# Last stage of a language-model tower: the projection dealt by PSUM bank among the feed-forward's products

**Trace summary.** One profiled execution on the slowest core, in us unless ns is written; L12 is line 12 of the kernel. 1 busy time (PEld: TensorE's weight loads), 2 busy tenths in 40 slices (PEclk: granted clock), 3 DMA queues, 4 the chain that ended last, 5 costly groups with the idle time before them and its releaser, 6 DMA issues. The chain is left out here.

```text
span 3653.6 us, 69996 instructions
## 1 busy us (share of the span) xinstructions
PE 3330.3 (91%) x23969; PEld 1934.0 (53%) x23969; DVE 2898.1 (79%) x2810; ACT 2784.4 (76%) x4727; POOL 1569.7 (43%) x1443
## 2 busy tenths in 40 slices
PE   7699999999999999788999999999998999986798
PEld 4333333333333333355766667777676777765554
DVE  2689999799989999255888988898888888897121
ACT  2178888688888888617899989888998898896233
POOL 3100000000000000005898988988888889897000
PEclk9689999799999999889999999999999999999899
DMA  5420220202020200141111111111111111112322
GB/s 171 104 38 5 41 30 14 40 5 39 6 40 5 40 5 7 38 142 36 47 59 59 53 59 47 64 64 59 58 49 58 48 59 59 53 53 81 117 75 81
DMA packets 95178, 192.41 MB, mean 53 GB/s; under 512 B 17856, under 2 KB 32992, under 8 KB 93344
## 3 DMA queue, kind: packets, MB, share of 16 engines
q1 hardware_dynamic: 79440, 170.08, 16.9%
q10 hardware_dynamic: 13904, 14.03, 1.2%
q0 software_dynamic: 1536, 4.20, 0.5%
HBM read 136.63 MB, written 51.12 MB: 51 GB/s over the span
## 5 line engine op out<-in xcount | busy, mean ns | idle before, releaser
L1187 POOL TENSOR_TENSOR m_g<-m_hs,m_cb 128x512 f32<-128x512 f32 x1024 | 1302.1, 1292 | 191.2 <-DVE m_hs L1322 182.1
L575 DVE TENSOR_REDUCE a_mx<-a_ps_m 128x2 f32<-128x1024 f32 x1024 | 1242.0, 1224 | 91.3 <-PE a_ps_m L433 69.0
L551 ACT ACTIVATE a_probs<-a_ps_s 128x512 f32<-128x512 f32 x2048 | 1111.4, 596 | 204.4 <-PE a_ps_s L463 151.4
L1322 DVE TENSOR_TENSOR_SCAN m_hs<-m_da,m_carry,m_ps_x 128x512 f32<-128x512 f32 x768 | 952.9, 1268 | 128.2 <-PE m_ps_x L1211 89.9
L433 PE MATMUL a_ps_m<-a_k,a_q 48*128 48x512 f32 x2048 | 773.0, 470 | 34.5 <-DMA a_q<-q_scr 20.0
L463 PE MATMUL a_ps_s<-a_q,a_k 50*128 50x512 f32 x2048 | 775.7, 459 | 12.7 <-issue 5.6
L1211 PE MATMUL m_ps_x<-m_ident,m_bu 128*128 128x128 f32 x4096 | 640.7, 280 | 106.6 <-DVE m_hs L1322 96.3
L1211 PEld LDWEIGHTS m_ps_x<-m_ident,m_bu 128*128 128x128 f32 x4096 | 490.5, 143 | 442.6 <-issue 331.4
L1282 ACT ACTIVATE m_da<-m_delta,m_a_cur 128x512 f32<-128x512 f32 x1024 | 722.6, 711 | 0.5 <-DVE m_hs L1322 0.4
L1267 ACT ACTIVATE m_bu<-m_dut,m_bt 128x512 f32<-128x512 f32 x896 | 639.2, 714 | 109.9 <-PE m_ps_x L1211 106.8
L470 PE MATMUL a_ps_o<-a_probs,a_v 128*32 128x256 f32 x8192 | 667.7, 398 | 8.7 <-ACT a_o L538 8.2
(11 more groups left out here) (136 smaller groups left out, 2360.0 us busy)
## 6 DMA issues: line engine op xcount, KB each, us to landing
m_cb<-c_scr SPq DMA_DIRECT2D x128, 512.0 KB, 3.6
y_scr<-m_ysb SPq DMA_DIRECT2D x16, 1024.0 KB, 6.7
ffn_y<-y_scr SPq DMA_DIRECT2D x16, 1024.0 KB, 10.2
a_k<-k_scr SPq DMA_DIRECT2D x96, 128.0 KB, 6.7
a_q<-q_scr SPq DMA_DIRECT2D x96, 128.0 KB, 9.0
q_scr<-p_partsq SPq DMA_DIRECT2D x16, 512.0 KB, 3.3
k_scr<-p_partsk SPq DMA_DIRECT2D x16, 512.0 KB, 3.3
m_xn<-xn_scr SPq DMA_DIRECT2D x16, 512.0 KB, 5.0
```

The costliest lines, as they stand in the source:

```text
L551: nc.scalar.activation(probs[:, t % PR, HEADS[j]], turned(i), ACT.Exp, scale=float(DK) ** -0.5).then_inc(exped, 1)
L575: nc.vector.reduce_max(mx[:, i:i + wide], ps_m[:, b:b + wide], AX.X).then_inc(m_maxed, 1)
L1187: nc.gpsimd.tensor_tensor(g[:, t % NG], hs[:, t % NHS], cb[:, quarter % 2, n % CQ], ALU.mult).then_inc(g_ok, 1)
L1322: nc.vector.tensor_tensor_scan(hs[:, t % NHS, rev], da[:, t % NDA, rev], ps_x[:, t % NX, rev], carry[:, n, i:i + 1] if p else 0.0, ALU.mul ...
```

**Timings so far.**

| what | value |
|---|---|
| time before, median of 3 runs (lowest, highest) | 3630.87 us (3621.93, 3643.5) |
| span of the profiled execution | 3653.6 us |
| PE busy, share of the span | 3330.3 us, 91% |
| DVE busy | 2898.1 us, 79% |
| ACT busy | 2784.4 us, 76% |
| POOL busy | 1569.7 us, 43% |
| last stage, from its first DMA issue to the end | about 3368 to 3653.6 us |

**Computes.**

```python
B, S, D, D_INNER, D_FF, RANK = 2, 2048, 256, 512, 1024, 64
h = tok_attention(x)                                   # stage 1 and 2
y_f, y_b = mamba_fwd(layernorm(h)), mamba_bwd(layernorm(h))   # stage 3, each [B, S, 512] before out_w
h = h + y_f @ f_out_w.T + y_b @ b_out_w.T              # last stage: projection
n = (h - mean(h)) / sqrt(var(h) + eps)
P = n @ U1;  G = gelu_tanh(P @ V1 + b1);  Q = G @ U2
out = h + Q @ V2 + b2
```

**Change tried.**

- `project` takes one tile t of 128 tokens. The semaphores `h_ps` and `h_ok` become one for each half (two tiles, one PSUM bank of `ps_h`).
- In chunk n, TensorE projects tiles 2 and 3 of chunk n+1 where the whole block stood, tile 0 of chunk n+2 between the second `up` and the first `down`, and tile 1 of chunk n+2 between the last `up` and the last two `down`s. Ahead of the loop stand all of chunk 0 and tiles 0 and 1 of chunk 1.
- The output product goes to banks 2 and 3 of `ps_g` (`ps_o`), so the second `up` waits for `res_ok`, and the projection doesn't.
- VectorE adds `h` and takes the statistics by halves. The square root stands after the fourth Gelu.
- Stores go from ScalarE's queue to SyncE's, whose program is unrolled; `wo` is loaded from ScalarE's queue. `y` may be loaded three chunks ahead in issue order, into the same two buffers.

```diff
+        ps_o = ps_g[:, 2:4].rearrange("p b (t d) -> p (b t) d", d=D)
...
-        h_ps, h_ok = s_("h_ps"), s_("h_ok")
+        h_ps = [s_("h_ps0"), s_("h_ps1", 2)]
+        h_ok = [s_("h_ok0"), s_("h_ok1")]
+        stat_ok = s_("stat_ok")
...
             def _(sp):
-                for z in range(2):
-                    sp.dma_start(wo[:, z * ND:(z + 1) * ND], ow_t[z]).then_inc(wo_in, 16)
-                for b, c, n, buf in batch_chunks(sp):
-                    sp.wait_ge(h_ps, ONE + n - buf)
-                    sp.wait_ge(hb_ok, ONE + n - buf)
+                def load(n):
+                    b, c, buf = n // NC, n % NC, n % 2
+                    if n >= 2:
+                        sp.wait_ge(h_ps[1], 2 + n - 1)
                     for z in range(2):
                         sp.dma_start(y[:, buf, z * ND:(z + 1) * ND],
...
+                    if n >= 2:
+                        sp.wait_ge(hb_ok, 2 + n - 1)
+                    sp.dma_start(h[:, buf], h_scr[n * 4:n * 4 + 4].rearrange("t p d -> p t d")).then_inc(y_in[buf], 16)
+
+                def store(n):
+                    sp.wait_ge(res_ok, ONE + n + 1)
+                    sp.dma_start(out[n * 4:n * 4 + 4].rearrange("t p d -> p t d"), res[:, n % 2]).then_inc(stored[n % 2], 16)
+
+                for n in range(3):
+                    load(n)
+                for n in range(NCH):
+                    if n + 3 < NCH:
+                        load(n + 3)
+                    store(n)
...
-                def project(n, buf):
-
-                    pe.wait_ge(y_in[buf], ONE + (n - buf) * 24 + 48)
-                    pe.wait_ge(h_ok, ONE + n)
-                    for t in range(4):
-                        for k in range(NY):
-                            last = nc.tensor.matmul(ps_h[:, t], y[:, buf, k, t * P:(t + 1) * P], wo[:, k],
-                                                    start=k == 0, stop=k == NY - 1)
-                    last.then_inc(h_ps, 1)
+                def project(n, buf, t):
+
+                    half = t // 2
+                    if t % 2 == 0:
+                        pe.wait_ge(y_in[buf], ONE + (n - buf) * 24 + 48)
+                        pe.wait_ge(h_ok[half], ONE + n)
+                    for k in range(NY):
+                        last = nc.tensor.matmul(ps_h[:, t], y[:, buf, k, t * P:(t + 1) * P], wo[:, k],
+                                                start=k == 0, stop=k == NY - 1)
+                    if t % 2:
+                        last.then_inc(h_ps[half], 1)
...
-                    if not last_chunk:
-                        pe.wait_ge(res_ok, ONE + n)
-                        project(n + 1, 1 - buf)
+                    if left >= 1:
+                        project(n + 1, 1 - buf, 2)
+                        project(n + 1, 1 - buf, 3)
                     pe.wait_ge(p_ok, ONE + n + 1)
 
                     def up(pair):
 
+                        if pair == 1:
+                            pe.wait_ge(res_ok, ONE + n)
...
                     up(0)
-                    for pair in range(1, NF // 2):
-                        up(pair)
-                        down(pair - 1)
-                    down(NF // 2 - 1).then_inc(q_ps, 1)
-                    if not last_chunk:
+                    up(1)
+                    if left >= 2:
+                        project(n + 2, buf, 0)
+                    down(0)
+                    up(2)
+                    down(1)
+                    up(3)
+                    if left >= 2:
+                        project(n + 2, buf, 1)
+                    down(2)
+                    down(3).then_inc(q_ps, 1)
+                    if left >= 1:
                         transposes(n + 1, 1 - buf)
-                        pe.wait_ge(h_ok, ONE + n + 2)
                     pe.wait_ge(q_ok, ONE + n + 1)
                     for t in range(4):
-                        last = nc.tensor.matmul(ps_h[:, t], qt[:, t * P:(t + 1) * P], wv2[:, :], start=True, stop=True)
+                        last = nc.tensor.matmul(ps_o[:, t], qt[:, t * P:(t + 1) * P], wv2[:, :], start=True, stop=True)
                     last.then_inc(o_ps, 1)
 
                 pe.wait_ge(wo_in, ONE + 2 * 16)
-                project(0, 0)
+                for t in range(4):
+                    project(0, 0, t)
+                for t in range(2):
+                    project(1, 1, t)
...
-                    act.wait_ge(res_ok, ONE + n + 1)
-                    act.dma_start(out[bass.ds(n * 4, 4)].rearrange("t p d -> p t d"), res[:, buf]).then_inc(stored[buf], 16)
-
-                ROOT_AT = 3
+
+                ROOT_AT = 4
+                for z in range(2):
+                    act.dma_start(wo[:, z * ND:(z + 1) * ND], ow_t[z]).then_inc(wo_in, 16)
...
-                def norm(n, buf):
-                    dve.wait_ge(h_ps, ONE + n + 1)
+                def first_half(n, buf):
+                    dve.wait_ge(h_ps[0], ONE + n + 1)
                     dve.wait_ge(y_in[buf], ONE + (n - buf) * 24 + 48)
-                    nc.vector.tensor_tensor(h[:, buf], ps_h[:, :, :], h[:, buf], ALU.add).then_inc(h_ok, 1)
-                    dve.wait_ge(h_ok, ONE + n + 1)
-                    normalize(nc, dve, h[:, buf], stats, mv, std[:, :], rstd[:, :], xn[:, buf], (step, mv_ok, std_ok, xn_ok), n)
+                    nc.vector.tensor_tensor(h[:, buf, 0:2], ps_h[:, 0:2], h[:, buf, 0:2], ALU.add).then_inc(h_ok[0], 1)
+                    dve.wait_ge(h_ok[0], ONE + n + 1)
+                    for t in range(2):
+                        last = nc.vector.bn_stats(stats[:, t], h[:, buf, t])
+                    last.then_inc(stat_ok, 1)
+
+                def second_half(n, buf):
+                    dve.wait_ge(h_ps[1], 2 + n + 1)
+                    nc.vector.tensor_tensor(h[:, buf, 2:4], ps_h[:, 2:4], h[:, buf, 2:4], ALU.add).then_inc(h_ok[1], 1)
...
+                def body(n, buf, left):
+                    if left >= 1:
+                        second_half(n + 1, 1 - buf)
+                    if left >= 2:
+                        first_half(n + 2, buf)
+                    finish(n, buf)
```

More of the change, by code:

```diff
@@ L1381, in mamba_out_and_ffn @@
         g_ps, g_ok, q_ps, q_ok, o_ps = s_("g_ps"), s_("g_ok"), s_("q_ps"), s_("q_ok"), s_("o_ps")
-        hb_ok, res_ok = s_("hb_ok"), s_("res_ok")
+        hb_ok, res_ok = s_("hb_ok", 2), s_("res_ok")
         stored = [s_("stored0"), s_("stored1")]
@@ L1388, in chunks @@
                 for buf in range(2):
-                    body(2 * i + buf, buf, False)
-            body(NCH - 2, 0, False)
-            body(NCH - 1, 1, True)
+                    body(2 * i + buf, buf, 2)
+            body(NCH - 2, 0, 1)
+            body(NCH - 1, 1, 0)
         with nc.Block() as block:
@@ L1395, in _ @@
             def _(sp):
-                for z in range(2):
-                    sp.dma_start(wo[:, z * ND:(z + 1) * ND], ow_t[z]).then_inc(wo_in, 16)
-                for b, c, n, buf in batch_chunks(sp):
-                    sp.wait_ge(h_ps, ONE + n - buf)
-                    sp.wait_ge(hb_ok, ONE + n - buf)
+                def load(n):
+                    b, c, buf = n // NC, n % NC, n % 2
+                    if n >= 2:
+                        sp.wait_ge(h_ps[1], 2 + n - 1)
                     for z in range(2):
                         sp.dma_start(y[:, buf, z * ND:(z + 1) * ND],
-                                     y_scr[z, bass.ds(b, 1), :, bass.ds(c * CH, CH)].rearrange("b (k p) s -> p (b k) s", p=P)
-                                     ).then_inc(y_in[buf], 16)
-                    sp.dma_start(h[:, buf], h_scr[bass.ds(n * 4, 4)].rearrange("t p d -> p t d")).then_inc(y_in[buf], 16)
+                                     y_scr[z, b, :, c * CH:(c + 1) * CH].rearrange("(k p) s -> p k s", p=P)).then_inc(y_in[buf], 16)
+                    if n >= 2:
[10 more added lines that the diff above has]
+                    store(n)
+                for buf in range(2):
+                    sp.wait_ge(stored[buf], ONE + 16 * NCH // 2)
             @block.gpsimd
@@ L1430, in transposes @@
                     last.then_inc(t_ps, 1)
-                def body(n, buf, last_chunk):
+                def body(n, buf, left):
                     pe.wait_ge(t_ok, ONE + n + 1)
@@ L1495, in body @@
                     for m in range(NF):
-                        if m == ROOT_AT and not last_chunk:
+                        if m == ROOT_AT and left >= 1:
                             root(n + 1)
@@ L1522, in _ @@
                 chunks(act, body)
-                for buf in range(2):
-                    act.wait_ge(stored[buf], ONE + 16 * NCH // 2)
             @block.vector
             def _(dve):
-                def norm(n, buf):
-                    dve.wait_ge(h_ps, ONE + n + 1)
+                def first_half(n, buf):
+                    dve.wait_ge(h_ps[0], ONE + n + 1)
                     dve.wait_ge(y_in[buf], ONE + (n - buf) * 24 + 48)
```

(33 more changed lines are left out.)

**Outcome.** Change in run time: -1.5%.

The changed kernel takes 3583.18 us (median of 4 runs, 3574.66 to 3586.07) against 3637.18 us (4 runs, 3621.93 to 3652.4). The ratio is 0.9848, with a 95% interval of 0.9814 to 0.9882: the kernel is faster by 1.5%. The forecast was 3596 us, between 3584 and 3610. The direction held; the time fell 0.8 us under the range.

What follows compares the result with a forecast made beforehand. The prediction took TensorE, with gaps, to bound the last stage. Six chunks' 23 us, the seventh's 2 and the start's 10 sum to 35 us, so 3630.9 - 35 = 3596 us, between 3584 and 3610 us.

Steps and rivals of the forecast that it cites:

- the main mechanism: Last stage: two projection quarters, 3.5 us each, fill TensorE's waits while ScalarE runs the Gelus and the root behind them.
- Steady chunks: Last stage, six chunks with both quarters: 12.22 - 8.3 = 3.9 us plus 0.28, less 0.3: 3.8 us each, 23 us.
- Just ahead of the projection: Steady chunk of the last stage: the 0.28 us wait at the projection was to be won.
- the new seams: Steady chunk of the last stage: new seams were to cost some 0.3 us of the gain.
- strongest way to a slower end: Loads queued between SyncE's stores land late: 7 us at seven projections, 49 us, giving 3645 us; over 0.5% slower, chance 0.02.
- The start: Start of last stage: half the second chunk's projection fills the wait, winning 6.8 us and about 3.5 by clock, 10 us.
- The seventh chunk: Last stage, chunk without dealt quarters: the later root lets both last `up` pairs run ahead of it, about 2 us.

**Why the time fell outside the range, though the main mechanism held.**

**The main cause: TensorE's waits in the last stage, and the low clock that followed them, are gone.** From the first projection to the end the last stage took 266.25 us before and 225.97 us after, 40.3 us less, for the same products. A steady chunk fell from 30.9 us on average to 26.60 us with no idle time on TensorE. TensorE's list of waits in the last stage, after:

```profile
PE ffn_ps_h L1437 <- DMA ffn_h<-h_scr: 25.7, 1, 25.7
PE ffn_ps_pq L1478 <- ACT ffn_hid L1528: 2.5, 4, 1.1
```

Before, the second line was 19.3 us in 18 waits, and there was one of 6.8 us for VectorE's first normalization. The waits in the loop came from ScalarE's square root for the next chunk, which stood between two Gelus and needs another function table, as its timeline before shows:

```profile
3497.50 1.28 ACT L1486 ACT_TABLE_LOAD   x1
3498.80 0.30 ACT L1486 ACTIVATE ffn_std<-ffn_mv,ffn_eps 128x4 f32<-128x4 f32 x1
3499.11 1.28 ACT L1499 ACT_TABLE_LOAD   x1
```

The two quarters of the projection, 3.65 us of TensorE's time each, now stand where TensorE waited for this.

**Steady chunks: right in kind, sized too small.** The prediction said that each of six chunks would win 3.8 us, 23 us in all. They won 26.0 us, 4.3 us each. This term is the step that failed by most. The prediction took the stretch from a chunk's first `up` to its transposes, 12.22 us, and subtracted 8.3 us for its products, the sum of the rows' durations. But rows of back-to-back products overlap: one of 1.08 us is followed by the next after 1.01 us. After the change the same products take 7.93 us of the chunk (15.23 us less two quarters of 3.65 us). So the stretch won 4.29 us and not 3.9 in the chunk that was read. Over the six chunks it took 12.39 us on average before (12.20 to 12.81), since the chunk that was read is one of the short ones here, so it won 4.46 us on average. Just ahead of the projection 0.19 us were won on average where 0.28 were counted, and the new seams cost 0.29 us where 0.3 were.

The cause was misread too, though that cost nothing in the sum. The prediction called the 12.22 us products and waits for ScalarE, and read a pair of `up` that took 2.08 us in place of 1.13 as stretched by such a wait. Four `up` instructions of that pair in the trace before, and then four of the pair ahead of the wait:

```profile
L1450 PE MATMUL ffn_ps_g<-ffn_pt,ffn_v 64*128 64x512 f32 x4 | 2.1, 1138 | 0.0
```

```profile
L1450 PE MATMUL ffn_ps_g<-ffn_pt,ffn_v 64*128 64x512 f32 x4 | 1.1, 641 | 0.0
```

The mean of one is 1138 ns against 641 ns (busy us, mean ns, idle before). The granted clock says why. Views of windows of the kernel before, ahead of TensorE's 2.05 us wait and behind it (PE busy, then PEclk, DMA share, GB/s):

```profile
3497.97:3499.10 1.13, 1.13 (x6) 1.00 0.00 0
3502.16:3504.17 2.01, 2.01 (x7) 0.50 0.41 49
```

So the slow pair ran at 1.2 GHz and the other at 2.4. Since the prediction subtracted products at their full-clock length, the time lost to the clock was in its sum under the wrong name; that this came out whole was luck. The granted clock of the whole stretch of six chunks was 0.94 before and 1.00 after. The kernel before (PE, PEld, DVE, ACT and POOL busy, then PEclk, DMA share, GB/s):

```profile
3432.86:3618.49 185.63, 169.42 (x698) 104.98 (x697) 41.58 (x96) 65.35 (x88) 0.00 (x0) 0.94 0.29 102
```

and the kernel after, four of its chunks:

```profile
3442.00:3548.40 106.40, 106.40 (x465) 68.77 (x464) 28.75 (x68) 42.73 (x58) 0.00 (x0) 1.00 0.28 94
```

The Trainium skill, page "TensorE: Matmul & The Clock Gate", Part 1, states that half rate is the default of the array's clock and that activity releases the full rate; the trace agrees, with 1.00 granted in the busy stretch ahead of the wait and 0.50 behind it. All seven waits of 2.05 us in the kernel before were followed by slow products. So there the wait and the slow products are one cost. How much of it is the clock, one chunk shows in a kernel that differed from before only in loads released a chunk earlier: its clock didn't fall behind the same wait, and it was 1.2 to 1.6 us shorter than its neighbours.

**What each part of the edit gives.** The prediction credited the dealt quarters with the whole gain of a steady chunk, and with the rest of the change in place they do give it: with the root put back behind the third Gelu, and nothing else altered, the steady chunks stayed at 26.60 us. But part of the gain can be had without them. Taken apart from the kernel before in one order, the 40.3 us of the last stage have these layers:

- SyncE's loads, each released when its own buffer is free, took 3.6 us from the last stage and made no measurable difference in the time. Of these, 2.0 us are ahead of the first `up`, where nothing was changed, and nearly all of the rest is in the chunk whose clock stayed up. So they are not shown to be the loads' gain, and each layer is uncertain by about 2 us, as the start spread from 43.6 to 45.5 us over four kernels that have it unchanged.
- With these loads, the root moved behind the fourth Gelu took another 15.3 us (262.69 to 247.38 us). It shortens the waits and keeps the clock up: a steady chunk went from about 30.7 to 28.4 us.
- The sums by halves, the output product's other banks and the stores on SyncE account together for the 2.0 us from there to 245.41 us.
- Dealing the quarters, at the start and in the chunks, took the last 19.4 us: 1.67 us in each of six chunks, 9.4 us at the start.

With quarters dealt the root's place is worth 1.2 us in the last stage, in the seventh chunk, in place of 15.3. So these two remedies overlap, and neither can be priced from the kernel before alone. The dealt quarters were not run without the earlier loads, the other banks and the stores on SyncE, so their gain alone stays open.

**The loads: the danger was named with the wrong sign.** The prediction's strongest way to a slower end was that loads queued between stores on SyncE would come late. They came in time: after the start TensorE waits for none. It was the loads before that were too late. With the later root alone, three of the seven later projections waited 3.1 to 3.2 us for their loads and took 15.6 to 15.8 in place of 14.05 us behind the wait; the kernel was no faster (ratio 1.001, 0.9989 to 1.0031). With each load released when its own buffer is free, the root's gain shows: 0.9952.

**The start: right, a little small.** The prediction had 10 us from the 6.8 us wait and the clock; it was 11.4 us. Its own rows give 3.9 us for the clock where it wrote 3.5. With the early quarters put behind the first transposes the start took 6.6 us more than after: a wait of 5.59 us, 1.8 us of slow products behind it, less the 1.19 us wait for ScalarE's copy of the transposes, which is then filled.

**The seventh chunk: 2.8 us where about 2 was said.** With the root put back, 1.17 us of it was lost though the clock stayed at 1.00, so that much is the shorter wait; the other 1.6 us are the clock, which fell there before and not after.

**The sum and the range.** The parts were said to give 35 us and gave 40.3 us in the last stage. From the prediction's base of 3630.9 us that would be 3590.6 us, inside the range. The measured time is 7.5 us lower still, and that part is not from the last stage: the prediction took the stages ahead as the same from run to run, a term put at nothing. Timed against its own runs of before the kernel won 54 us (43 to 68 us by the interval), 14 us more than the last stage gave. The likeliest account is drift of the stages that the change leaves alone. The stage ahead of the last, the Mamba stage, ended at 3362.3 us in the profiled run of before and at 3329.0 us after, but also at 3332.5 us in the kernel that is before but for the root's place, and at 3311.9 and 3346.2 us in two kernels that differ from one another only by that. The changed kernel with the root put back, 1.2 us longer in its last stage, was 37.7 us faster by the medians of 10 runs against 28 (23 to 46 us by the interval). So the change is worth about 40 us, and the prediction's second fault was a range with its lower end 12 us from the forecast, while the three runs that it had of the kernel before spread over 21.6 us already. What moves these stages from run to run was not tried. It goes with the clock: of the 28 runs of the kernel before, the shortest, 3611.30 us, had a mean granted clock of 0.961, and the longest, 3656.11 us, one of 0.950.

**What to carry to other kernels.**

Where an engine waits in a loop, look for the same instruction at two durations, and count the slow ones behind the wait as part of its cost. Fill the wait with work that doesn't depend on what is waited for, and don't add up two remedies for one wait. Take the time of a row of back-to-back products from start to start, not from their durations. Before shortening a chunk, look how close its loads land to their use, since a wait removed upstream can come back as one for DMA. Before explaining a difference, compare the stages that the change doesn't touch.

**What the runs showed of the hardware.**

- A wait of 2.05 us on TensorE was followed by a low clock in most chunks but not all: in all seven of the kernel before, and in six of seven of the kernel with the earlier loads alone. There one steady chunk kept the full clock after the same wait and lasted 29.54 in place of 30.7 to 31.1 us. So did the seventh chunk of the changed kernel with the root put back, after six chunks in which TensorE never waited. After waits of 0.49 and 1.14 us in one chunk, no steady chunk of the kernels with the later root slowed down, unless a load was late too.
- The clock bears on the transposes as well: eight took 1.94 us behind a wait of 5.59 or 6.84 us and 1.04 to 1.09 us in a busy stretch.
- Switching ScalarE to the square root and back cost two table loads of 1.28 us and 0.30 us of work. The Trainium skill, page "ScalarE: Activation LUTs", "What ACT_TABLE_LOAD costs", has about 1283 ns for the load, and the traces agree. The same section of the Trainium skill adds a drain of about 1380 ns to every switch, which these traces don't show: the square root starts 1.30 us after the start of its load.
- Loading the projection's weights from ScalarE's queue rather than ahead of the first chunks on SyncE's didn't bring the first projection nearer: TensorE waited 25.04 us ahead of it before and 25.74 us after, both times, by the trace, for the load of `h`.
